# A twelve-layer Perceiver kernel: x moved block by block, another order of loads for the experts, first low parts on VectorE

### What does this kernel compute?

```python
x = x + _L0_xattn_ref(_layernorm(x, axis=-1), ctx_1024, mask_Bx1xS2x1_bk0, ...)
...
x = x + _L0_ffn_ref(_layernorm(x, axis=-1), L0_ffn_gate_w, L0_ffn_gate_b, L0_ffn_w1, L0_ffn_b1, L0_ffn_w2, L0_ffn_b2)
...
def _L3_ffn_ref(x, Wr, Wg, Wu, Wd, Sg, Su, Sd):
    ...
    shared = jax.nn.silu(xf @ Sg) * (xf @ Su) @ Sd
    probs = jax.nn.softmax(xf @ Wr, axis=-1)
    topk_p, topk_i = jax.lax.top_k(probs, K)
    ...
    def step(acc, ew):
        wg, wu, wd, c = ew
        y = jax.nn.silu(xf @ wg) * (xf @ wu) @ wd
        return (acc + y * c[:, None], None)
    routed, _ = jax.lax.scan(step, jnp.zeros_like(xf), (Wg, Wu, Wd, cw.T))
    return (routed + shared).reshape(b, s, d)
```

### What does the change do?

x is loaded in four transfers with a semaphore each, for which the mean of `layer_norm` waits block by block, and `start` waits only for `ident` and `ones`; the other twelve constants are put at the front of the loads of the first `layer_norm`. In `gates` the low parts of the first expert's weights are made by VectorE after the gates are found, no longer by GpSimd. In `experts_sum` the biases and gate rows of the first two experts are issued ahead of the second expert's weights. In the last layer each block of x is stored as soon as its last expert is added, and the separate store is left out.

```diff
@@ layer_norm
+    x_in, core.x_in = core.x_in, ()
...
             def mean(t):
+                if x_in:
+                    pe.wait_ge(x_in[t], 16)
                 if t >= 2:
                     pe.wait_ge(centred, START + t - 1)
@@ start
+    core.x_in = [core.ctx.enter_context(nc.semaphore(f"x_in{t}")) for t in range(NB)]
+    early = ("ident", "ones")
...
-            sp.dma_start(core.x[:, :, :], core.dram["x"].rearrange("(k p) n -> p k n", p=P)).then_inc(loaded, 16)
-            for i, (name, tile) in enumerate(core.consts.items()):
-                sp.dma_start(tile[:, :], core.dram[name]).then_inc(loaded, 16)
-            sp.wait_ge(loaded, START + 16 * (1 + len(core.consts)))
+            for t in range(NB):
+                sp.dma_start(core.x[:, :, blk(t)], chunks(core.dram["x"])[:, :, blk(t)]).then_inc(core.x_in[t], 16)
+                if t == 0:
+                    for name in early:
+                        sp.dma_start(core.consts[name][:, :], core.dram[name]).then_inc(loaded, 16)
+            sp.wait_ge(loaded, START + 16 * len(early))
...
+    core.pending += [(tile[:, :], core.dram[name]) for name, tile in core.consts.items() if name not in early]
@@ gates, GpSimd
-            for i, (tile, high, low) in enumerate(zip(whole, high_w, low_w)):
-                pool.wait_ge(w_highs, START + i + 1)
-                nc.gpsimd.tensor_tensor(low[:, :, :], tile[:, :, :], high[:, :, :].bitcast(F32), ALU.subtract)\
-                  .then_inc(w_lows, 1)
-            pool.wait_ge(w_lows, START + len(whole))
@@ gates, VectorE
             nc.vector.tensor_tensor(two[:, :, :], two[:, :, :], e[:, :, :], ALU.mult).then_inc(found, 1)
+            for i, (tile, high, low) in enumerate(zip(whole, high_w, low_w)):
+                dve.wait_ge(w_highs, START + i + 1)
+                low_part(nc, low[:, :, :], tile[:, :, :], high[:, :, :])
@@ experts_sum, SyncE
-            fetch_weights(1)
             for j in range(2):
                 fetch_rest(j, j)
+            fetch_weights(1)
...
+            if final is not None:
+                for t in range(NB):
+                    sp.wait_ge(added, START + 4 + ((experts - 1) * NB + t + 1) * KC)
+                    sp.dma_start(chunks(final)[:, :, blk(t)], acc[:, :, blk(t)]).then_inc(stored, 16)
+                sp.wait_ge(stored, START + 16 * NB)
@@ perceiver
-        store(core, core.x, out)
+        if layers < len(steps):
+            store(core, core.x, out)
```

More of the change, by code:

```diff
@@ L1652, in gates @@
         ones = sb("ones", [1, N])
-        (block, logits_ready, step, exped, found, turned, taken, kept, filled, aside_done, highs, w_in, w_highs,
-         w_lows) = mem.enter_context(
+        (block, logits_ready, step, exped, found, turned, taken, kept, filled, aside_done, highs, w_in,
+         w_highs) = mem.enter_context(
             phase(core, "logits_ready", "step", "exped", "found", "turned", "taken", "kept", "filled",
-                  "aside_done", "highs", "w_in", "w_highs", "w_lows"))
+                  "aside_done", "highs", "w_in", "w_highs"))
         earlier_first = bcast(core.consts["rank16"][:, 0:E], NG)
@@ L1760, in expert_tiles, with experts_sum @@
     return whole, high, low
-def experts_sum(core, kind, x, acc, gate_rows, experts, tiles, w1, w2, b1=None, b2=None, hidden=None):
+def experts_sum(core, kind, x, acc, gate_rows, experts, tiles, w1, w2, b1=None, b2=None, hidden=None, final=None):
     nc = core.nc
@@ L1785, in experts_sum @@
         (block, loaded0, loaded1, w_loaded, h_made, h_ready, y_made, y_gated, added, glu_ready, passed, w_highs,
-         w_lows, h_highs, h_lows) = mem.enter_context(
+         w_lows, h_highs, h_lows, stored) = mem.enter_context(
             phase(core, "loaded0", "loaded1", "w_loaded", "h_made", "h_ready", "y_made", "y_gated", "added",
-                  "glu_ready", "passed", "w_highs", "w_lows", "h_highs", "h_lows"))
+                  "glu_ready", "passed", "w_highs", "w_lows", "h_highs", "h_lows", "stored"))
         arrived = [loaded0, loaded1]
@@ L2727, in perceiver @@
         core = Core(nc, ctx, dram)
+        core.out = out
         start(core)
@@ L3030, in l3_ffn @@
           (tiles[0], tiles[1][0], tiles[2][0], (d["L3_ffn_Wgu"], d["L3_ffn_Wd"])), shared=2, split=False)
-    experts_sum(core, "glu", parts, core.x, scratch["gates"], 18, tiles, d["L3_ffn_Wgu"], d["L3_ffn_Wd"], hidden=P)
+    experts_sum(core, "glu", parts, core.x, scratch["gates"], 18, tiles, d["L3_ffn_Wgu"], d["L3_ffn_Wd"], hidden=P,
+                final=core.out)
 def shape_constants():
```

### Where does the old version spend its time?

One profiled execution on the slowest core, in us unless ns is written; L12 is line 12 of the kernel. 1 busy time (PEld: TensorE's weight loads), 2 busy tenths in 40 slices (PEclk: granted clock), 3 DMA queues, 4 the chain that ended last, 5 costly groups with the idle time before them and its releaser, 6 DMA issues. The chain is left out here.

```text
span 3656.3 us, 101665 instructions
## 1 busy us (share of the span) xinstructions
PE 3074.0 (84%) x42002; PEld 2129.6 (58%) x42002; DVE 1979.8 (54%) x3611; ACT 1243.9 (34%) x2356; POOL 478.2 (13%) x742
## 2 busy tenths in 40 slices
PE   6789999885599997889877768859897978877998
PEld 3367774334378875777744445534544557755776
DVE  3556666745455553555535578462303543337998
ACT  3346653120144543444423410320312332222332
POOL 3133330000100002333313320010000000000000
PEclk8889999985699998999987879879998989988999
DMA  2032113201111102111100011410002410002221
GB/s 70 2 73 53 50 38 127 84 14 21 54 35 46 53 17 56 40 40 40 35 8 14 2 59 58 146 52 9 24 0 74 144 53 2 2 6 78 79 79 71
DMA packets 114158, 174.61 MB, mean 48 GB/s; under 512 B 18706, under 2 KB 86866, under 8 KB 106962
## 3 DMA queue, kind: packets, MB, share of 16 engines
q1 hardware_dynamic: 113908, 170.94, 15.4%
HBM read 164.13 MB, written 4.68 MB: 46 GB/s over the span
## 5 line engine op out<-in xcount | busy, mean ns | idle before, releaser
L117 PE MATMUL banks<-x_high,w_high 128*128 128x512 f32 x800 | 319.4, 399 | 35.7 <-DVEq L1982 17.9
L269 POOL TENSOR_TENSOR diag<-sb_ident,rstd 128x512 f32<-128x512 f32 x68 | 70.7, 1039 | 1884.9 <-DVE rstd L306 1884.9
L117 PE MATMUL banks<-x_low,w_high 128*128 128x512 f32 x800 | 316.3, 395 | 0.0
L117 PE MATMUL banks<-x_high,w_low 128*128 128x512 f32 x800 | 315.8, 395 | 0.0
L1283 ACT ACTIVATE p<-banks,neg 128x257 f32<-128x257 f32 x512 | 201.1, 477 | 155.8 <-DVE neg L1334 155.8
L229 ACT ACTIVATE sq<-cen 128x1024 f32<-128x1024 f32 x68 | 71.9, 1057 | 422.2 <-DVE cen L276 422.2
L117 PEld LDWEIGHTS banks<-x_high,w_high 128*128 128x128 f32 x800 | 153.0, 191 | 81.3 <-DVEq L1982 12.5
L108 DVE TENSOR_TENSOR h_low<-h,h_high 128x512 fp32r<-128x512 f32 x200 | 137.0, 689 | 114.3 <-ACT h L1908 113.5
L1328 DVE COPY k_t<-banks 128x514 f32<-128x514 f32 x128 | 88.8, 694 | 202.3 <-PE banks L117 202.3
L1334 DVE TENSOR_REDUCE neg<-banks 128x2 f32<-128x514 f32 x256 | 165.4, 687 | 55.3 <-PE banks L1220 28.8
L117 PE MATMUL banks<-h_high,w_high 128*128 128x512 f32 x400 | 164.7, 412 | 16.1 <-DVE h_low L108 12.0
(11 more groups left out here) (420 smaller groups left out, 6801.2 us busy)
## 6 DMA issues: line engine op xcount, KB each, us to landing
gate<-scratch_gates SPq DMA_DIRECT2D x34, 1024.0 KB, 4.8
ctx<-in_ctx_t SPq DMA_DIRECT2D x128, 257.0 KB, 2.8
rows<-in_ctx SPq DMA_DIRECT2D x32, 1024.0 KB
w<-in_L_ffn_w SPq DMA_DIRECT2D x16, 512.0 KB, 5.0
q<-in_L_ffn_up_weights SPq DMA_DIRECT2D x7, 1024.0 KB, 4.9
q<-in_L_ffn_down_weights SPq DMA_DIRECT2D x7, 1024.0 KB, 4.7
w<-in_L_ffn_Wgu SPq DMA_DIRECT2D x18, 256.0 KB, 2.7
v_tail<-scratch_tails SPq DMA_DIRECT2D x8, 544.0 KB, 9.8
```

Of the source, the lines that this page charges most:

```text
L117: ins = pe.matmul(to, w, x, start=(n == 0), stop=(n == last))
L269: nc.gpsimd.tensor_tensor(diag[:, t % 2, :, :], bcast(core.ident[:, :], 4), bcast(rstd[:, 4 * t:4 * t + 4], P, 2), ALU.mult).then_inc(diag ...
```

### What were the times without the change?

| what | value |
|---|---|
| time, median of 3 runs | 3659.08 us (3655.77 to 3660.65) |
| profiled execution: its own time | 3658.32 us |
| profiled execution: span | 3656.3 us |
| PE busy | 3074.0 us (84%) |
| DVE busy | 1979.8 us (54%) |
| ACT busy | 1243.9 us (34%) |
| POOL busy | 478.2 us (13%) |
| mean granted TensorE clock | 0.908 |

### Did it help?

New time over old: 0.9959, so close to no change.

With the change the kernel takes 3638.65 us (median of 9 runs, 3635.3 to 3649.86); the kernel before took 3656.04 us beside it (9 runs, 3648.0 to 3660.93). The ratio is 0.9959, with a 95% interval of 0.9948 to 0.997: about 15 us faster (11 to 19) by the ratio, while the medians are 17.4 us apart. The profiled execution took 3645.95 us, with a span of 3643.8 us. The runs of one kernel spread over 13 to 15 us here, so what follows compares short stretches of the traces more than whole spans.

What follows compares the result with a forecast made beforehand. The prediction took TensorE to be idle, waiting for transfers, at the points the change touches. Its gains, 3 + 4 + 1 + 1.5 + 4 = 13.5 us, took 3659.1 to 3645.5 us, range 3637 to 3654.

Steps and rivals of the forecast that it cites:

- Start: Before the first projection: fewer loads precede the first matmul, so the projection starts near 27 us, not 30.30; gain 3 us.
- Order of the experts' loads: Expert stages: first expert's rows no longer wait behind weights; 4 us in layer 0, 1 us in two others together.
- Low parts: Gates of three stages: the work fits VectorE's idle time in layers 0 and 3, without GpSimd beside its chain; 1.5 us.
- End: Final store of x: a last quarter block lands in about 3 us, not 6.9, and one barrier goes; gain 4 us.
- The strongest way to the other side: Experts: second expert's weights 10 us later, 6 us stalls in three stages, no start gain; 3664 us; chance of slower 0.05.

### Why was the prediction right, and where its sizes were off?

The main cause of the measured gain of 15 us is that three waits became shorter, 13.2 us together by the traces. GpSimd no longer holds up the chain of small operations with which VectorE finds the gates (4.0 us in layer 0, 0.85 in layer 3); biases and gate rows of the first expert arrive sooner (2.9 us in layer 0, 1.4 in layer 1); and three quarters of the store of x run under the last expert (4.0 us). With the start put back and all else kept, the kernel took 3640.12 us against 3638.99 as changed: the block-wise load of x is no measurable part of it, to some 3 us either way.

The prediction summed 3 (start) + 4 + 1 (experts' loads) + 1.5 (low parts) + 4 (end) = 13.5 us and said 3645.5 us, in a range of 3637 to 3654. Direction and sum held, but two terms were off, and it was luck that they covered for one another. That 3638.65 us lies near the lower end of the range is in part the kernel before, which took 3656.04 us beside it and not 3659.1.

**Start: 3 us forecast, none found.** The step that failed is that the projection, which started at 30.30 us and waits for all loads of its phase, "can move to about 27". The last of these loads was issued at 24.43 us in the kernel before, at 26.02 after, and in the three traces with the new start and all loads kept the projection followed that issue by 4.7 to 5.2 us (26.02 to 31.21, 25.96 to 30.83, 25.04 to 29.77); so even with the old time of issue it could start at about 29 us at best, an estimate from these rows. Moving the twelve constants behind the first matmul changed the order of the loads, not what must have arrived before the projection. Here are the stretches up to the projection and just after it, of the kernel before and then of the kernel after (columns: stretch, its length, busy us of each engine with the count of instructions, granted clock of TensorE, busy share of the DMA engines, GB/s):

```profile
0.00:30.30 30.30, 13.15 (x212) 6.25 (x213) 6.44 (x8) 7.36 (x9) 3.25 (x10) 1.00 0.64 207
30.30:37.00 6.70, 6.70 (x17) 2.85 (x15) 1.91 (x2) 1.19 (x2) 0.36 (x1) 1.00 0.01 2
```

```profile
0.00:31.20 31.20, 13.79 (x212) 6.24 (x213) 7.65 (x9) 7.36 (x9) 3.60 (x10) 0.93 0.66 201
31.20:37.00 5.80, 5.79 (x7) 2.50 (x8) 0.00 (x0) 0.60 (x1) 0.00 (x0) 0.51 0.01 3
```

207 GB/s x 30.3 us and 201 GB/s x 31.2 us are both 6.3 MB: the same bytes, in nearly the same time. In the kernel before, the layer norm ran beside the last loads and the projection followed it at once; after, the layer norm was over by 24.6 us and TensorE stood idle for 6.57 us. Then the projection ran at a granted clock of 0.51 of full speed, that is at 1.2 GHz and not 2.4, and its eight matmuls took 6.48 us against 3.60. So the earlier start was lost again in the wait and in slower matmuls: the first matmul of the attention behind the projections started at 67.53 to 69.17 us in those three traces, and at 64.90 to 67.55 in the four with the old start. That it was the loads is shown by the changed kernel with thirteen of them issued only later: there the projection began at 24.40 us at the full clock. The Trainium skill, "TensorE: Matmul & The Clock Gate", section "What's actually happening", says that the throttled state is the default and that activity releases it; the drop to 0.51 after 6.57 us of idle time agrees. One number stays open: the kernel before with the new start alone took 0.9989 of its time (0.9979 to 0.9999), some 4 us less, which its trace does not show.

**Order of the experts' loads: 5 us forecast, 4.3 found.** The mechanism was right. In layer 0 the first ReLU came 5.3 to 6.3 us after the first matmul in the five traces of kernels with the new order of loads and 7.7 to 9.3 in the three without (means 5.8 and 8.6); by the last addition of that stage the gain had not been lost (means 359.8 and 363.4 us from the first matmul). In layer 1 the stage took 98.0 us in place of 99.4 (means); in layer 3 nothing changed (335.16 us from the first matmul to the last addition, against 335.23).

**Low parts: 1.5 us forecast, 4.9 found.** This was the term mis-sized the other way. It took the idle time of VectorE during the transposes, 3.67 us, as the place where the work fits, which was right, but put too little on what GpSimd had cost: in layer 0, while GpSimd worked for 4.69 us, two small operations of VectorE took 2.14 and 2.31 us in place of 0.29, 3.9 us more together. In layer 3 one operation fell from 1.28 to 0.43 us; in layer 1 one fell from 1.28 to 0.29 us, but the stretch hardly changed (20.58 us before, 20.45 after), as the low part took VectorE 0.68 us there. That it is the holding and not the slower engine was shown by leaving the work on GpSimd and only starting it after the gates were found: the stretch in layer 0 fell from 14.05 to 10.17 us, with the work on VectorE to 9.81, and the kernel took 0.9984 of its time (0.9973 to 0.9995). The Trainium skill, "SBUF — State Buffer", section "Summary: rules for kernel authors", states that when a VectorE instruction has two inputs in on-chip memory and a GpSimd instruction reads that memory, the second to issue fully blocks until the first has finished. Layer 0 agrees, with 2.14 and 2.31 us for operations with two inputs that began after GpSimd, while a reduction with one input that began 0.02 us after GpSimd took 0.28 us. In layer 1 the trace does not bear the order out: the held operation began at 2119.45 us, 0.24 us before GpSimd's addition at 2119.69 (spans on GpSimd are rough).

**End: 4 us forecast, 4.0 found.** From the start of the last addition to the end passed 3.94 us, where 7.93 had. The store by blocks was not run by itself; but this stretch took 3.93 or 3.94 us in all four kernels that have it and 7.93 or 7.94 in the four that do not.

**The strongest way to the other side did not come, but was near in layer 1.** It was that the second expert's weights, behind 2 MB of gate rows, hold ScalarE and VectorE up, for 3664 us; its own terms (18 us of stalls, no gain at the start) add up to 3659.1 + 18 - 10.5 = 3666.6. The timeline of the kernel after in layer 1:

```profile
2154.29 0.62 ACT L1906 CAST w_high<-w 128x512 fp32r<-128x512 f32 x1 [24.81 <-DMA w<-in_L_ffn_We]
...
2154.82 0.69 DVE L1977 TENSOR_TENSOR k<-k,y 128x512 f32<-128x512 f32 x1
2155.43 0.68 DVE L108 TENSOR_TENSOR w_low<-w,w_high 128x512 fp32r<-128x512 f32 x1
```

ScalarE waits for the weights and ends at 2154.91 us; VectorE comes to need them at 2155.43. About 0.5 us were to spare. ScalarE's cast came 9.4 us after the stage's first matmul, where it came 2.5 us after it in the kernel before: the weights were later by about 7 us, not 10.

### What carries over to other kernels?

An early start is worth only what the next wait lets through: add up the bytes that must have arrived before the first operation that waits for all of them, and if they are the same as before, defer loads rather than reorder them. A short operation on VectorE that takes many times its usual duration, with no wait beside it, is one to compare with what GpSimd runs at that moment; here moving GpSimd's work in time gained nearly as much as moving it to another engine. A semaphore that several transfers share makes each user wait for the slowest of them, so put the transfers behind it in the order in which they are needed.

### What did the runs show of the hardware that was not expected?

The holding does not show as idle time: the held operation's own duration grows. In layer 1's gates it is still there after the change, and larger than any of the three gains, beside an addition that GpSimd does on x; these rows are from the timeline of the kernel after.

```profile
2119.69 8.79 POOL L2960 TENSOR_TENSOR sb_x_T<-sb_x_T,xn 128x4096 f32<-128x4096 f32 x1
...
2119.45 9.18 DVE L1737 TENSOR_TENSOR z<-z,top 128x128 f32<-128x128 f32 x1
```

An operation that takes 0.29 us in layer 0 takes 9.18 us there (8.92 in the kernel before), and ends 0.15 us after GpSimd does. What that stage would take without it was not tried.
